# Bias tables, stage ends and stage starts rearranged in a four-stage transformer kernel

**Trace summary.** The page is one execution under the profiler, slowest core; times in us unless marked ns, Lnnn a source line. Parts: engine busy times, 40 slices in busy tenths (PEclk is TensorE's granted clock), DMA queues, the critical chain, the costliest instruction groups (busy, mean ns, idle before and its releaser), DMA issues. The chain is left out here.

```text
span 2276.4 us, 60133 instructions
## 1 busy us (share of the span) xinstructions
PE 2167.4 (95%) x17346; PEld 1744.8 (77%) x17347; DVE 1614.7 (71%) x4233; ACT 1300.0 (57%) x2974; POOL 1041.2 (46%) x1153
## 2 busy tenths in 40 slices
PE   7999999969999999994999999999997999999998
PEld 4555555549998888883888888888875999888887
DVE  7999999956765454543888888888885685544454
ACT  5999999945333223231877777777884523232222
POOL 5788888732434555543222222222104153455554
PEclk9999999979999999997999999999998999999999
DMA  4777777753544554338333333333213365445433
GB/s 129 187 189 187 191 189 189 189 157 119 175 164 111 119 109 109 56 49 243 121 100 102 104 100 91 100 101 102 80 34 112 114 183 169 107 111 108 105 55 49
DMA packets 242472, 285.13 MB, mean 125 GB/s; under 512 B 31250, under 2 KB 202514, under 8 KB 240210
## 3 DMA queue, kind: packets, MB, share of 16 engines
q1 hardware_dynamic: 206802, 221.74, 34.1%
q0 software_dynamic: 27264, 37.46, 10.1%
q10 hardware_dynamic: 8224, 23.60, 3.0%
HBM read 166.99 MB, written 99.18 MB: 117 GB/s over the span
## 5 line engine op out<-in xcount | busy, mean ns | idle before, releaser
L2430 PE MATMUL f_bank<-f_ring,f_late_r 128*128 x1704 | 455.4, 403 | 3.4 <-issue 3.4
L1206 DVE CUSTOM_DVE_ANT_0 ab_e_t<-ab_s,ab_toep 128x512 f32<-128x512 f32 x512 | 348.2, 685 | 74.7 <-PE ab_s L1342 69.2
L435 ACT ACTIVATE aa_e_t<-aa_s,aa_neg_max 128x512 f32<-128x512 f32 x512 | 349.4, 707 | 32.9 <-DVE aa_neg_max L512 32.5
L1111 ACT ACTIVATE ab_e_t<-ab_e_t,ab_neg_max 128x512 f32<-128x512 f32 x512 | 346.7, 718 | 10.4 <-DVE ab_neg_max L1206 10.2
L512 DVE TENSOR_REDUCE aa_neg_max<-aa_s 128x1 f32<-128x512 f32 x512 | 333.5, 678 | 20.1 <-PE aa_s L640 18.6
L2430 PEld LDWEIGHTS f_bank<-f_ring,f_late_r 128*128 128x128 f32 x1704 | 300.4, 188 | 56.7 <-issue 4.7
L1350 PE MATMUL ab_et<-ab_ident_r,ab_e_t 128*128 128x128 f32 x2048 | 315.9, 277 | 1.5 <-DVE ab_e_T L1216 0.8
L1962 ACT ACTIVATE f_gate<-f_bank 128x512 f32<-128x512 f32 x142 | 84.8, 597 | 349.3 <-PE f_bank L2430 349.3
L1350 PEld LDWEIGHTS ab_et<-ab_ident_r,ab_e_t 128*128 128x128 f32 x2048 | 237.4, 141 | 55.9 <-issue 23.9
L2249 DVE TENSOR_TENSOR f_hid_T_low<-f_bank,f_hid_T_high 128x512 fp32r<-128x512 f32 x142 | 98.2, 692 | 254.7 <-ACT f_hid_T_high L1973 254.7
L1342 PE MATMUL ab_s<-ab_k_T,ab_q_apart 128*128 128x512 f32 x512 | 246.4, 482 | 22.0 <-DMA ab_k_T<-queries_and_keys 18.6
(11 more groups left out here) (247 smaller groups left out, 4283.1 us busy)
## 6 DMA issues: line engine op xcount, KB each, us to landing
aa_k_T<-aa_qk_T SPq DMA_DIRECT2D x128, 128.0 KB, 2.5
experts_up<-aa_w_split SPq DMA_DIRECT2D x32, 512.0 KB, 3.4
f_ring<-experts_up SPq DMA_DIRECT2D x32, 512.0 KB, 5.3
queries_and_keys<-ab_hl_T SPq DMA_DIRECT2D x32, 512.0 KB, 3.1
ab_q_apart<-queries_and_keys SPq DMA_DIRECT2D x248, 64.0 KB, 2.4
ab_k_T<-queries_and_keys SPq DMA_DIRECT2D x120, 128.0 KB, 2.8
f_ring<-experts_up ACTq DMA_DIRECT2D x6, 2048.0 KB, 8.8
token_rows<-f_xn_all SPq DMA_DIRECT2D x16, 518.0 KB, 9.2
```

Of the source, the lines that this page charges most:

```text
L435: nc.scalar.activation(e_t[:, g, e, :], S[e][:], ACT.Exp, bias=shift, scale=-1.0, accum_out=den[:, g, e:e + 1]).then_inc(exp_done, 1)
L1111: nc.scalar.activation(e_t[:, q, :], e_t[:, q, :], ACT.Exp, bias=neg_max[:, q:q + 1], scale=-1.0)\
L1206: nc.vector.tensor_tensor_reduce(out=e_t[:, s % 8, :], in0=S[(k * 16 + s) % 3][:], in1=toep[:, s, at:at + SEQ], scale=1.0, scalar=3.0e38, ...
L2430: last = nc.tensor.matmul(bank[:], x_T_parts[x_part][:, p, k, :], ring[:, slot, up_weights(k, w_part, col)], start=x_part + w_part + k == ...
```

**Timings so far.**

| | before |
|---|---|
| time, median of 3 runs | 2279.51 us (2276.91 to 2280.08) |
| the profiled execution: its time, its span | 2278.09 us, 2276.4 us |
| TensorE (PE) busy | 2167.4 us, 95% |
| VectorE (DVE), ScalarE (ACT), GpSimd (POOL) busy | 1614.7, 1300.0, 1041.2 us |
| mean granted clock of TensorE | 0.978 of full speed |
| bias tables at B's start, from 1030 to 1085 us | 6 transfers of 512 KB on ScalarE's queue, 2 of 512 KB and 8 of 384 KB on SyncE's |
| B's first 8 query transfers on SyncE | issued in 5.19 us |
| first tokens of the second FFN | issued at 1724.08 us, used by VectorE from 1726.78 us |
| VectorE's clearing of a buffer at that start | 1724.37 to 1725.28 us |
| TensorE's longest wait for VectorE in the first FFN | 2.1 us, for the places of the tokens (the row stores are issued ahead of it from 601.67 to 610.68 us) |

**Task.**

```python
def attn_a(X_embed, Wq, bq, Wk, bk, Wv, bv, Wo, bo):      # 16 heads
    Q, K, V = X_embed @ Wq + bq, X_embed @ Wk + bk, X_embed @ Wv + bv
    Q, K, V = (a.reshape(N, heads, L, dh) for a in (Q, K, V))
    scores = jnp.einsum('neax,nebx->neab', Q * (1 / sqrt(H)), K)
    A = jax.nn.softmax(scores, axis=2)
    Out = jnp.einsum('neab,neax->neax', A, V)
    return Out.reshape(N, L, H) @ Wo + bo

def attn_b(x, W_qkv, b_qkv, W_out, b_out, rel_bias):       # 16 heads, D_K = 16, MAX_REL = 256
    q, k, v = split(x @ W_qkv + b_qkv)
    scores = jnp.einsum('bihd,bjhd->bhij', q, k) / jnp.sqrt(jnp.float32(D_K))
    rel = jnp.clip(idxs[:, None] - idxs[None, :] + MAX_REL, 0, 2 * MAX_REL)
    scores = scores + jnp.transpose(rel_bias[rel], (2, 0, 1))[None]
    attn = jax.nn.softmax(scores, axis=-1)
    return jnp.einsum('bhij,bjhd->bihd', attn, v).reshape(B, S, D) @ W_out + b_out

def ffn(x, Wg, Ws1, Ws3, Ws2, We1, We3, We2):              # FF_DIM = 512, 8 experts, top 2
    gates = jax.nn.sigmoid(xf @ Wg)
    vals, idx = jax.lax.top_k(gates, TOP_K)
    w = scatter(vals / vals.sum(axis=-1, keepdims=True), idx)
    shared = silu(xf @ Ws1) * (xf @ Ws3) @ Ws2
    h = silu(einsum('td,edf->tef', xf, We1)) * einsum('td,edf->tef', xf, We3)
    return (shared + jnp.einsum('tef,efd,te->td', h, We2, w)) / 3

x = x + attn_a(layernorm(x)); x = x + ffn(layernorm(x))
x = x + attn_b(layernorm(x)); x = x + ffn(layernorm(x))
```

**Change tried.** The buffer of normalised rows is now allocated once for all stages. In attention A the first four tiles' results are loaded into it before the stage ends, and after the last step the row sums are issued ahead of the output product of the tile before.

```diff
+def first_rows(xn_all):
+    return xn_all[:, 0:2 * GT, 0:D]
 def build_attention_a(nc, x_in, Wq, bq, Wk, bk, Wv, bv, Wo, bo, x_out, v_d, rs_d, token_rows, rel_bias, ext_d,
-                      experts, up_d, down_d):
+                      experts, up_d, down_d, xn_all):
...
             post_loads(TILES - 1, 1, TILES // 2 - 1)
+            for p in range(2):
+                sp.wait_ge(y_stored[p], 16 * GT)
+            sp.dma_start(first_rows(xn_all), x_out[0:2 * GT * P, :].rearrange("(a p) n -> p a n", p=P))\
+                .then_inc(x_loaded[0], 16)
             store_y(TILES - 2, 0, TILES // 2 - 1)
             store_y(TILES - 1, 1, TILES // 2 - 1)
+            sp.wait_ge(x_loaded[0], 16 * (TILES // 2 + 1))
             sp.wait_ge(blanks_filled, 16 * len(token_rows))
...
             transpose_o(TILES - 2, 0)
-            output(TILES - 2, 0)
             row_sums(TILES, 4 * TILES - 2, 2)
             row_sums(TILES, 4 * TILES - 1, 3)
+            output(TILES - 2, 0)
             transpose_o(TILES - 1, 1)
```

```diff
-def build_attention_b(nc, x_in, W_qkv, b_qkv_d, W_out, b_out, x_out, ext_d, hl_d):
+NEAR = HEADS // 2
+def skewed_rows(ext_d):
+    return ext_d[:, P - 1:P - 1 + P * (EXT - 1)].rearrange("h (p w) -> p h w", w=EXT - 1)
+def near_tables(xn_all):
+    row = D + 3
+    return xn_all[:].rearrange("p t n -> p (t n)")[:, 4 * row:4 * row + NEAR * TOEP]\
+        .rearrange("p (h w) -> p h w", h=NEAR)
+def build_attention_b(nc, x_in, W_qkv, b_qkv_d, W_out, b_out, x_out, ext_d, hl_d, xn_all):
...
         minus_half = sb("minus_half", [P, 1])
-        toep = sb("toep", [P, HEADS, TOEP])
+        toep = sb("toep", [P, HEADS - NEAR, TOEP])
+        near = near_tables(xn_all)
         x_t = sb("x_t", [P, 2, D])
...
         ACT_OUT, ACT_XT = 0, 6
+        END_OT, END_DIVIDE, END_OUT, END_COPY, END_WO, END_Y = (2, 9), (4, 11), (7, 13), (7, 12), (10, 15), (10, 15)
         DVE_STATS, DVE_QK, DVE_Y, DVE_V, DVE_O = 1, 3, 5, 9, 13
+        END_BANK = {N * 16 - 5: M[0], N * 16 - 4: S[2], N * 16 - 3: S[0], N * 16 - 2: S[1]}
+        END_O = ET[0]
+        def final(i):
+            return isinstance(i, int) and i == N - 1
+        def et_bank(i, s):
+            return END_BANK.get(16 * i + s, ET[s % 2]) if isinstance(i, int) else ET[s % 2]
+        def o_bank(group):
+            return END_O if isinstance(group, int) and group == 4 * N - 1 else O
         def group_of(s, first):
...
             store_parts(0, 0)
+            load_k(sp, 0, 0)
             load_x(5, 5)
             store_parts(1, 1)
-            load_k(sp, 0, 0)
-            load_x(6, 6)
             store_parts(2, 2)
...
             load_k(sp, 2, 2)
-            for h in range(12, HEADS, 2):
+            load_x(6, 6)
+            for p in range(2):
+                sp.wait_ge(k_moved[p], 2 * 64)
+            for h in range(NEAR, HEADS, 2):
                 load_tables(sp, h, False)
...
             copy_xn_T(0, 0)
-            act.wait_ge(wqk_loaded, 2 * 16)
-            for h in range(0, 12, 2):
-                load_tables(act, h, False)
             for j in range(AHEAD):
...
                 for s in range(16):
-                    if (s - ACT_LAG) % 2 == 0 and has(16 * i + s, ACT_LAG):
+                    late = final(i) and s >= 14
+                    if (s - ACT_LAG) % 2 == 0 and has(16 * i + s, ACT_LAG) and not late:
                         copy_et(i, s - ACT_LAG)
                     g = group_of(s, ACT_O)
-                    if g is not None and has(4 * i + g, 0):
+                    if g is not None and has(4 * i + g, 0) and not late:
                         copy_o(i, g, k)
...
                         copy_o_T(i - 3)
+                    if final(i) and s == END_COPY[0]:
+                        copy_o_T(N - 3)
+                    if final(i) and s == END_COPY[1]:
+                        copy_o_T(N - 2)
                     if s == ACT_XT and to_come(i, AHEAD + 1):
...
             run(act, step)
+            copy_et(N, -6)
+            copy_o(N, -3, N)
             copy_et(N, -4)
...
                 copy_o(N, g, N)
-            for j in range(N - 3, N):
-                copy_o_T(j)
+            copy_o_T(N - 1)
...
                 for s in range(16):
-                    if isinstance(i, int) and i == 0 and s % 4 == 0:
-                        dve.wait_ge(toep_loaded[s // 4], 2 * 16)
-                    if isinstance(i, int) and i == 1 and s == 0:
-                        dve.wait_ge(toep_rest, 8 * 16)
-                    if (s - DVE_LAG) % 2 == 1 and has(16 * i + s, DVE_LAG):
+                    if isinstance(i, int) and i == 0 and s >= NEAR and s % 4 == 0:
+                        dve.wait_ge(toep_loaded[(s - NEAR) // 4], 2 * 16)
+                    if isinstance(i, int) and i == 1 and s == NEAR:
+                        dve.wait_ge(toep_rest, (HEADS - NEAR) // 2 * 16)
+                    if (s - DVE_LAG) % 2 == 1 and has(16 * i + s, DVE_LAG) and not (final(i) and s == 15):
                         copy_et(i, s - DVE_LAG)
                     add_bias(i, k, s)
-                    if s == DVE_O and has(i, 2):
+                    if s == DVE_O and has(i, 2) and not final(i):
                         divide(i - 2, k)
+                    for n, j in enumerate((N - 2 - 1, N - 2)):
+                        if final(i) and s == END_DIVIDE[n]:
+                            divide(j, j)
+                    if final(i) and s == END_Y[0]:
+                        add_residual(N - 3, N - 3)
                     if s == DVE_QK and to_come(i, AHEAD):
...
             run(dve, step)
-            for s in (-5, -3, -1):
+            for s in (-7, -5, -3, -1):
                 copy_et(N, s)
-            for j in (N - 2, N - 1):
-                divide(j, j)
-            for j in range(N - 3, N):
-                add_residual(j, j)
+            add_residual(N - 2, N - 2)
+            divide(N - 1, N - 1)
+            add_residual(N - 1, N - 1)
...
                 n = 16 * i + s
+                bank = et_bank(i, s)
                 wait(pe, exp_done, n + 1)
-                wait(pe, et_by_dve if s % 2 else et_by_act, 8 * i + s // 2)
+                if bank is M[0]:
+                    wait(pe, norm_done, N - 1)
+                elif bank is not ET[s % 2]:
+                    wait(pe, max_done, n + 2)
+                elif isinstance(i, int) and i == N:
+                    wait(pe, et_by_dve, 8 * N - 3)
+                else:
+                    wait(pe, et_by_dve if s % 2 else et_by_act, 8 * i + s // 2)
                 for c in range(IB):
-                    last = nc.tensor.transpose(ET[s % 2][:, c * P:(c + 1) * P], e_t[:, s % 8, c * P:(c + 1) * P],
-                                               ident[:])
-                last.then_inc(et_ps, 1)
+                    end = nc.tensor.transpose(bank[:, c * P:(c + 1) * P], e_t[:, s % 8, c * P:(c + 1) * P], ident[:])
+                end.then_inc(et_ps, 1)
...
                 wait(pe, et_by_dve, 2 * (group + 1))
-                wait(pe, o_copied, group)
+                wait(pe, o_copied, group - 1 if o_bank(group) is END_O else group)
                 b = gk // (4 * IB) % 2
...
                     for q in range(4):
-                        last = nc.tensor.matmul(O[q * VW:(q + 1) * VW, 0:P], v_t[:, b, c, gk % 4 * 4 + q, :],
+                        end = nc.tensor.matmul(o_bank(group)[q * VW:(q + 1) * VW, 0:P], v_t[:, b, c, gk % 4 * 4 + q, :],
                                                 e_T[:, gk % 2, q, c, :], start=c == 0, stop=c == IB - 1)
-                last.then_inc(pv_done, 1)
+                end.then_inc(pv_done, 1)
...
                         output(i - 3)
-                    if s == PE_OT and has(i, 2):
+                    if s == PE_OT and has(i, 2) and not final(i):
                         wait(pe, xn_T_ready, at_most(m + 2))
                         transpose_o(i - 2, k)
+                    for n, j in enumerate((N - 3, N - 2)):
+                        if final(i) and s == END_OT[n]:
+                            wait(pe, norm_done, j)
+                            transpose_o(j, j)
+                        if final(i) and s == END_OUT[n]:
+                            wait(pe, y_ready, j)
+                            transpose_out(j, j)
+                        if final(i) and s == END_WO[n]:
+                            output(j)
+                    if final(i) and s == 15:
+                        transpose_e(i, s - PE_LAG)
                     if s == PE_V and to_come(i, AHEAD):
...
                         values(4 * i + g, 4 * (k + BODY) + g)
-                    if has(16 * i + s, PE_LAG):
+                    if has(16 * i + s, PE_LAG) and not (final(i) and s == 15):
                         transpose_e(i, s - PE_LAG)
...
             run(pe, step)
-            for s in range(PE_PV - 3):
-                g = group_of(s, PE_PV)
-                if g is not None:
-                    values(4 * N + g, 4 * N + g)
-                if s < PE_LAG:
```

(80 more changed lines are left out.)

**Estimate beforehand.** The prediction took TensorE (95% busy) to bound the kernel, with gains mostly at the seams between stages. Its terms, 9 + 5.5 + 3 + 2 + 2 + 3 - 1, about 23 us, gave 2256 us, range 2246 to 2268.

**Outcome.** Faster: a run takes 0.87% less time than it did.

| | before | after |
|---|---|---|
| time, median | 2279.8 us (2276.91 to 2286.1) | 2259.8 us (2256.09 to 2262.81) |
| ratio | | 0.9913, 95% interval 0.99 to 0.9927 |
| the profiled execution: time, span | 2278.09, 2276.4 us | 2262.81, 2260.9 us |

The kernel became 20.0 us faster by the medians. The page's busy times have hardly moved (TensorE had 2167.4 us). So TensorE's idle time in the span went from 109.0 to 94.3 us, which is 14.7 of the 15.5 us.

What follows compares the result with a forecast made beforehand.

Steps and rivals of the forecast that it cites:

- The row stores: Both FFNs: row stores between residuals spare a 2.1 us wait behind them, about 1.5 us each, 3 us.
- The bias tables: Start of B: half the tables come during the first FFN, TensorE's 18.6 us wait for keys is cut by 9 us.
- a collision with the first FFN's gathers: First FFN: the table transfers collide with gathers, costing 1 us.
- B's end: End of B: two output chains (5 us) and an older tile's turn (1.5 us) move into the last step, counted 5.5 us.
- The FFNs' first tiles: Starts of both FFNs: of 10.4 us idle before the first transpose, 1.5 us goes in each, 3 us in all.
- A's end: End of A: last row sums start near 467.0 instead of 468.09, moving the turn of 475.69 by about 2 us.
- The sigmoid between two silus: Both FFNs: of 1.55 us of TensorE idle at the sigmoid about 1.1 goes, 2 us in all.
- The way in which the prediction thought that the change could lose all its gains: Tables delay first FFN's scatter-adds, B's first step waits for tables, last step stalls VectorE: 2286 us; chance of slower 0.03.

**Why the prediction came out right in its sum and wrong in its parts.**

The forecast was 2256 us (2246 to 2268), and 2259.8 us was measured. The direction and the sum held, but the sum was right by luck: one term was about 5 us too small, another about 6 us too large, and the two errors cancelled. The largest single cause of the measured 20 us is a few lines of the diff: storing the normalised rows one group at a time between the residuals. Put into the kernel before by itself it made it 7.5 us faster (4.8 to 10.3), and taking it out of the changed kernel cost 9.4 us by the medians, 6.8 by the ratios.

- **The row stores, forecast 3 us, worth 7 to 9 us.** The prediction took 1.5 us in each FFN, a part of TensorE's 2.1 us wait behind the stores. The step that failed was pricing a stall by its wait. The lines of SyncE in the kernel before:

```profile
601.67 9.01 SPq L1708 DMA_DIRECT2D token_rows<-f_xn_all  x8
610.81 1.93 SPq L1703 DMA_DIRECT2D after_f<-f_x_r  x1
620.54 0.35 SPq L1699 DMA_DIRECT2D f_x_r<-after_a  x1
```

The small store of a tile's sum (128 KB), issued right behind the eight row stores, landed 9.7 us later; with the row stores apart such stores land after 2.6 us (median). SyncE waited 7.8 us for it before it could load the next residual into the same buffer. VectorE waited 3.2 us for that residual, TensorE 2.1 us for VectorE. Behind the wait TensorE's granted clock fell: in the traced execution it was 1.00 until 625.5 us, 0.50 (the lower of its two levels, 1.2 instead of 2.4 GHz) from 626 to 629 us and 1.00 again from 630. Four products took 1.05 us there instead of 0.64. The 20 us stretch around the wait lacks 37 of 170 matmuls, 4.4 us. By the products' starts, an estimate: 2.1 us of wait, 0.6 us in which three products wait one by one for what VectorE writes, 1.5 us of lower clock. With the row stores apart as the only change the FFNs were 3.9 and 5.3 us shorter. A count of instructions in equal stretches of a steady stage would have given that before the change.

- **The bias tables, forecast 9 - 1 = 8 us, worth 1 to 3.** (1.1 us by the ratios, 2.0 in the traces, 2.7 by the medians when all tables were put back to B's start; not clear of the noise.) The prediction expected the 18.6 us wait for B's keys to shrink by 9 us, to the time that ScalarE needs to issue 16 transfers. B's first score comes 5.3 us earlier after the first FFN's last product (42.2 against 47.4 us), and with all tables put back to B's start it comes 7.0 us later. So the saving was real, but the forecast of 9 was too high: the wait is still 13.4 us. Only the landing behind the issue got faster, and what is left of it had no place in the forecast. ScalarE's last key transfer before B's first score was issued at 1067.3 us before and its data let the score start at 1076.15; in the changed kernel 1065.5 and 1068.95. The issue itself, 16 transfers one after another on ScalarE, took 10.5 us in both (1057.5 to 1068.0 and 1055.4 to 1065.9 us).

  The price on the other side, a collision with the first FFN's gathers, was sized at 1 us and is 5.0 in these traces: four transfers of 896 KB were issued within 2.25 us, a gather of rows came late, and TensorE waited 2.3 us for it (the DMA engines moved 403 GB/s meanwhile) and then worked at the lower clock (0.50 from 878 to 880 us). It varies: in two other traced kernels with the same burst the hole in the stretch of 20 us was 3.0 and 1.6 us instead of 4.0, and in the last of them the granted clock stayed at 1.00 behind a wait of 1.5 us. Loading the same tables one head after the other took the wait and the drop away, and the first FFN became 3.6 us shorter. The Trainium skill, page "DMA: Bandwidth & Descriptors", section "Issuing engines are not separate DMA queues", says that transfers from ScalarE, SyncE and GpSimd run on the same 16 DMA engines and interleave whoever started them; the trace agrees: SyncE's tables delayed GpSimd's gather.

- **B's end, forecast 5.5 us, worth 3 to 4.** The prediction moved two output chains and an older tile's turn, 6.5 us, from behind the last step into it. The way from the last score to the last output product shrank as forecast, from 16.0 to 11.1 us. The moved work was counted as nearly free (a discount of 1 us, for VectorE), but the last step's 16 scores now span 17.85 us instead of 15.8: it is TensorE that had no room there, busy for 17.75 of 17.9 us. With B's end put back alone the kernel took 2263.66 us, 3.9 us more by the medians; the traces say 2.9.

- **The FFNs' first tiles, already in SBUF when an FFN starts, forecast 3 us, worth 3.5.** TensorE's idle time at the two starts went from 10.55 to 8.76 and from 10.41 to 8.73 us. As forecast, VectorE's clearing of a buffer now ends last before the statistics (from 1715.81, 0.91 us long, the statistics at 1716.64). This term and the next two were read from the traces and not taken apart by a run.

- **A's end, the row sums ahead of an output product, forecast 2 us, worth 1.7** in the trace, counted from A's last score to the turn of its last tile (11.6 against 9.9 us).

- **The sigmoid between two silus, forecast 2 us, at most 1.7.** The wait behind it went from 1.55 to 0.40 us in each FFN, with a new one of 0.3 us. The second FFN took 540.3 us with the row stores apart alone and also in the changed kernel, so nothing of it shows in that stage's time.

The parts add up to 7 to 9 us for the rows, 1 to 3 for the tables, 3 to 4 for B's end, 3.5 and 1.7, together 16 to 21 us against 20.0 measured, which leaves nothing large unexplained. The way in which the prediction thought that the change could lose all its gains, tables colliding with the first FFN's transfers, did occur. It cost up to 5 us, and it is the reason why the first FFN is no shorter than before (539.7 against 539.3 us) though its stall behind the row stores is gone.

**What to carry to other kernels.**

Price a stall of a busy TensorE by the instructions missing from the stretch around it, not by the wait in the list: four waits of 2.0 to 3.1 us here, with products at half the clock behind them, cost 3.0 to 5.4 us. The length of the wait alone did not tell whether the clock would fall: behind one of 2.8 us and one of 1.5 us it stayed at 1.00, and they cost 3.5 and 1.6 us. Moving a transfer out of a stage's start into a busy stage only moves the collision, unless the transfer is paced there: the same 3.7 MB cost 5.0 us as four transfers at once and 1.4 us when each waited for the one before, by the first FFN's time in one execution each. In a queue that also carries small transfers which an engine is waiting for, spread the large ones between them: behind eight row stores at once a small store took 9.7 us to land, between single ones 2.6 (median).

**What the runs showed of the hardware.**

At B's start quieter DMA engines (194 instead of 273 GB/s on average from 1030 us on) did not speed the first tiles' preparation: from the first FFN's last product to the last tile's first split it took 28.7 us before, 28.6 after. One delay in it that no transfer sets shows in the changed kernel's timelines of GpSimd and VectorE:

```profile
1039.99 1.81 POOL L1092 MEMSET ab_v_t<- 128x2048 f32 x1
...
1044.30 3.51 POOL L1094 MEMSET ab_q_apart<- 128x4096 f32 x1
```

```profile
1035.44 0.41 DVE L1294 TENSOR_SCALAR ab_xn<-ab_x_t,ab_mean_var,ab_rstd 128x256 f32<-128x256 f32 x1 [0.29 <-POOL ab_rstd L1074]
...
1040.08 1.86 DVE L1294 TENSOR_SCALAR ab_xn<-ab_x_t,ab_mean_var,ab_rstd 128x256 f32<-128x256 f32 x1 [0.99 <-POOL ab_rstd L1074]
...
1044.38 3.57 DVE L1294 TENSOR_SCALAR ab_xn<-ab_x_t,ab_mean_var,ab_rstd 128x256 f32<-128x256 f32 x1
```

The same operation of VectorE took 0.41 us at 1035.44 us, but 1.86 us when it began just behind GpSimd's memset of 1.81 us, and 3.57 us just behind that of 3.51 us. In the kernel before it is the same (3.57 us at 1046.79, the memset from 1046.71). The Trainium skill, page "SBUF — State Buffer", section "Who interferes with whom", says that VectorE's tensor_scalar can take a port pair that it shares with GpSimd, and that whoever comes second is blocked for the other's whole instruction; the trace agrees, with these rows. No run here moved the memsets, so what that would be worth is open.
